# First norm and packings at the end of VectorE's step; second norm on GpSimd, in a patch embedding, attention and mixture kernel

### What is the reference?

```
h = patches(x) @ w.T + b                       # [64, 196, 128], K = 768
h = h + attention(layernorm(h), Wq, Wkv, Wo)   # 8 heads, over the 64 images, per place
z = layernorm(h)
ew = expert weights from top 2 of softmax(mean(z) @ router_w.T)   # per image
h = h + sum_e ew[e] * (gelu(z @ W1[e] + b1[e]) @ W2[e] + b2[e])   # 6 experts, F = 341
```

### Which lines change?

`h1` and its save semaphore get two buffers. VectorE's step no longer begins with packings: it masks, takes both maxima in a row, and only at its end packs all four halves of the duo n+3, does the Newton step of the norm and applies the first norm, one step earlier than before. GpSimd applies the second norm, after the two shifts and ahead of the two divisions. TensorE's `turn_both` is split: `z` is turned right behind the values, `z2` after the embedding of tile 0 and the turns of tile 1, and the embedding of tile 1 comes behind the first turn of the probabilities. ScalarE takes the first exponential earlier and the guess of the norm ahead of the last eviction. The diff leaves out the two save semaphores' creation and the waits for them at the stage's end.

```diff
         sm = sb("sm", [P, 2, HEADS, IMAGES], at=one)
         pe_ = sb("pe_", [P, 2, HEADS, IMAGES], at=one)
         pT = sb("pT", [P, 2, PAIRS, P], at=one)
-        h1 = sb("h1", [P, 2, D], at=one)
+        h1 = sb("h1", [P, 2, 2, D], at=one)
         z2 = sb("z2", [P, 2, D], at=one)
         smax = sb("smax", [P, 2, HEADS], at=one)
         ssum = sb("ssum", [P, 2, HEADS], at=one)
...
                 for a in range(2):
                     place = m.turn * (2 * GRID) + ((m.k // HALF_W * 2 + a) * GRID + m.k % HALF_W * 2)
                     sp.dma_start(h1_dram[:, bass.ds(place, 2), :],
-                                 h1[a * IMAGES:(a + 1) * IMAGES, :, :]).then_inc(h1_saved, 16)
+                                 h1[a * IMAGES:(a + 1) * IMAGES, m.k % 2, :, :]).then_inc(h1_saved[m.k % 2], 16)
 
             def next_strip(m):
                 return m.turn + (m.k // HALF_W + 1)
...
                                    sinv[:, e, :].unsqueeze(2).to_broadcast([P, HEADS, IMAGES]),
                                    ALU.mult).then_inc(p_ready, 1)
 
+            def finish_z2(last):
+
+                pool.wait_ge(newton, last.plus(1).count(3, 9))
+                pool.wait_ge(h1_done, last.count(2, 2))
+                until(pool, z2T_ready, last.count(1, 0))
+                for e in range(2):
+                    pool.tensor_scalar(z2[:, e, :], h1[:, last.k % 2, e, :], moments[:, 1, e, 0:1], rstd[:, 1, e:e + 1],
+                                       ALU.subtract, ALU.mult).then_inc(z2_ready, 1)
+
             def step(n):
                 if n.real():
                     shift(n, 0)
                     shift(n, 1)
+                if n.plus(-2).real():
+                    finish_z2(n.plus(-2))
+                if n.real():
                     divide(n, 0)
                     divide(n, 1)
             steps(pool, step)
...
                     take_x(emb, 0, 1)
                 if n.real():
                     take_vw(n, 1, 0)
+                    exponent(n, 0)
                     take_vw(n, 1, 1)
-                    exponent(n, 0)
                 if key.real():
                     take_z(key)
+                if n.real():
+                    exponent(n, 1)
                 if emb.real():
                     take_x(emb, 1, 0)
                     take_x(emb, 1, 1)
                 if n.real():
-                    exponent(n, 1)
                     take_vw(n, 0, 0)
                     take_vw(n, 0, 1)
                 if last.real():
...
                 if key.real():
                     for i in range(PAIRS):
                         take_kq(key, i)
+                if emb.real() or prev.real():
+                    guess_rstd(n)
                 if n.real():
                     take_p(n, 1)
-                if emb.real() or prev.real():
-                    guess_rstd(n)
 
             def step_and_split(n):
                 step(n)
...
                                        start=(k == 0), stop=(k == KT - 1))
                 mm.then_inc(proj_ready, 1)
 
-            def turn_both(n):
-
-                key, last = n.plus(1), n.plus(-2)
-                if n.real():
-                    pe.wait_ge(masked, n.count(2, 2))
-                if last.real():
-                    pe.wait_ge(z2_ready, last.count(2, 2))
-                    for e in range(2):
-                        mm = pe.transpose(z2_ps[:, e * P:(e + 1) * P], z2[:, e, :], ident[:, :])
-                    mm.then_inc(z2T_ready, 1)
-                if key.real():
-                    pe.wait_ge(z_ready, key.count(2, 2))
-                    for e in range(2):
-                        mm = pe.transpose(z_ps[:, e * P:(e + 1) * P], z[:, e, :], ident[:, :])
-                    mm.then_inc(zT_ready, 1)
+            def turn_z(n):
+
+                if n.plus(-1).real():
+                    pe.wait_ge(masked, n.count(2, 0))
+                pe.wait_ge(z_ready, n.count(2, 2))
+                for e in range(2):
+                    mm = pe.transpose(z_ps[:, e * P:(e + 1) * P], z[:, e, :], ident[:, :])
+                mm.then_inc(zT_ready, 1)
+
+            def turn_z2(n):
+
+                if n.plus(2).real():
+                    pe.wait_ge(masked, n.count(2, 6))
+                pe.wait_ge(z2_ready, n.count(2, 2))
+                for e in range(2):
+                    mm = pe.transpose(z2_ps[:, e * P:(e + 1) * P], z2[:, e, :], ident[:, :])
+                mm.then_inc(z2T_ready, 1)
 
             def keys(m, i):
 
...
                     for e in (1, 0):
                         for q in range(2):
                             values(n, e, q)
-                turn_both(n)
+                if key.real():
+                    turn_z(key)
                 if emb.real():
+                    project(emb, 0)
                     turn_x(emb, 1, 0)
                     turn_x(emb, 1, 1)
-                    project(emb, 0)
-                    project(emb, 1)
+                if last.real():
+                    turn_z2(last)
                 if n.real():
                     turn_p(n, 0)
+                if emb.real():
+                    project(emb, 1)
                 if key.real():
                     for i in range(PAIRS):
                         keys(key, i)
...
 
                 key, last = n.plus(1), n.plus(-2)
                 if key.real() or last.real():
+                    if n.plus(-3).real():
+                        dve.wait_ge(z2_ready, n.count(2, -4))
                     newton_step(n.plus(-1))
                 if key.real():
                     until(dve, zT_ready, key.count(1, 0))
                     for e in range(2):
                         norm_apply(0, e, h0[:, key.tile(e) % HALF_W, :], z[:, e, :], z_ready)
-
-            def finish_z2(last):
-
-                until(dve, z2T_ready, last.count(1, 0))
-                for e in range(2):
-                    norm_apply(1, e, h1[:, e, :], z2[:, e, :], z2_ready)
 
             def apply_mask(n, e):
 
...
 
                 if e == 0:
                     dve.wait_ge(pv_ready, m.count(2, 2))
-                    until(dve, h1_saved, m.count(32, 0))
-                    if not m.looped():
-                        until(dve, z2_ready, m.count(2, 0))
-                dve.tensor_tensor(h1[:, e, :], y_ps[:, e * D:(e + 1) * D], h0[:, m.tile(e) % HALF_W, :],
+                    until(dve, h1_saved[m.k % 2], m.k // 2 * 32)
+                    until(dve, z2_ready, m.count(2, -2))
+                dve.tensor_tensor(h1[:, m.k % 2, e, :], y_ps[:, e * D:(e + 1) * D], h0[:, m.tile(e) % HALF_W, :],
                                   ALU.add).then_inc(h1_done, 1)
 
             def add_bias(m, e):
...
 
             def step(n):
                 emb, key, prev = n.plus(2), n.plus(1), n.plus(-1)
-                if emb.real():
-                    pack(emb, 1, 0)
-                    pack(emb, 1, 1)
                 if n.real():
                     apply_mask(n, 0)
                     apply_mask(n, 1)
                     maximum(n, 0)
-                finish_z(n)
-                if n.real():
                     maximum(n, 1)
-                if n.plus(-2).real():
-                    finish_z2(n.plus(-2))
                 if prev.real():
                     add_attention(prev, 0)
                     add_attention(prev, 1)
                     for e in range(2):
                         dve.wait_ge(h1_done, prev.count(2, e + 1))
-                        dve.bn_stats(stats[:, 1, e, :], h1[:, e, :]).then_inc(stats_done[1], 1)
+                        dve.bn_stats(stats[:, 1, e, :], h1[:, prev.k % 2, e, :]).then_inc(stats_done[1], 1)
                 if n.real():
                     sum_and_invert(n, 0)
                 if key.real():
...
                     dve.tensor_tensor(zT_lo[:, :, :], z_ps[:, 0:2 * P].rearrange("p (a t) -> p a t", t=P),
                                       zT_hi[:, :, :].bitcast(F32), ALU.subtract).then_inc(zT_lo_done, 1)
                 if n.real():
+                    sum_and_invert(n, 1)
                     move_vw(n, 0)
                     move_vw(n, 1)
-                    sum_and_invert(n, 1)
-                if n.plus(3).real():
-                    pack(n.plus(3), 0, 0)
                 if emb.real():
                     add_bias(emb, 0)
                     add_bias(emb, 1)
...
                     dve.wait_ge(stats_done[0], emb.count(2, 2))
                 if prev.real():
                     dve.wait_ge(stats_done[1], prev.count(2, 2))
-                if n.plus(3).real():
-                    pack(n.plus(3), 0, 1)
+                    until(dve, z2_ready, prev.count(2, 0))
                 for which, m in ((1, prev), (0, emb)):
                     if m.real():
                         for e in range(2):
                             mom = dve.bn_aggr(moments[:, which, e, :], stats[:, which, e, :])
                 if emb.real() or prev.real():
                     mom.then_inc(moments_done, 1)
+                if n.plus(3).real():
```

(18 more changed lines are left out.)

### What does the profiler show before the change?

One profiled execution on the slowest core, in us unless ns is written; L12 is line 12 of the kernel. 1 busy time (PEld: TensorE's weight loads), 2 busy tenths in 40 slices (PEclk: granted clock), 3 DMA queues, 4 the chain that ended last, 5 costly groups with the idle time before them and its releaser, 6 DMA issues.

```text
span 1115.1 us, 29030 instructions
## 1 busy us (share of the span) xinstructions
PE 1021.8 (92%) x10475; PEld 937.3 (84%) x10475; DVE 862.9 (77%) x2325; ACT 785.3 (70%) x1624; POOL 232.9 (21%) x255
## 2 busy tenths in 40 slices
PE   3899999999999999999999999998499999999998
PEld 2888888888888888888888888887399999999997
DVE  1577777877778877778777888887768888888887
ACT  2577667676777667776676767667378888888885
POOL 2122222322223222223222232222300000000000
PEclk9999999999999999999999999999689999999999
DMA  9760625153333515260606060000001111111111
GB/s 183 146 110 11 106 44 77 31 91 65 52 60 61 89 30 83 36 110 11 105 12 110 11 110 11 7 11 11 25 15 44 44 44 43 43 43 43 43 44 46
DMA packets 114643, 63.10 MB, mean 57 GB/s; under 512 B 90939, under 2 KB 114264, under 8 KB 114520
## 3 DMA queue, kind: packets, MB, share of 16 engines
q1 hardware_dynamic: 114232, 60.98, 30.1%
q10 hardware_dynamic: 288, 0.46, 0.1%
HBM read 48.58 MB, written 12.85 MB: 55 GB/s over the span
## 4 chain that ended last, share of the span: by engine, by line
PE 70%; DVE 23%; issue 4%; SPq 1%; DMA 1%; ACT 0%; POOL 0%; DVEq 0%
PE bank L762 12%; PE bank L711 9%; PE bank L709 9%; PE bank L710 9%; DVE z L1013 8%; PE bank L749 6%; PE s_ps L819 5%; DVE smax L1054 5%; DVE newt L1005 5%; PE bank L827 4%; PE bank L940 4%; DVE sm L1048 3%; PE s_ps L711 2%; PE s_ps L709 2%; PE s_ps L710 2%
## 5 line engine op out<-in xcount | busy, mean ns | idle before, releaser
L565 ACT ACTIVATE vw<-bank 64x512 f32<-64x512 f32 x294 | 173.4, 590 | 136.8 <-PE bank L808 132.0
L660 ACT ACTIVATE g<-bank,b_col 128x392 f32<-128x392 f32 x256 | 150.6, 588 | 54.0 <-PE bank L711 44.8
L474 POOL TENSOR_TENSOR sm<-sm,smax 128x512 f32<-128x512 f32 x98 | 103.8, 1059 | 397.8 <-DVE smax L1054 397.8
L1048 DVE TENSOR_TENSOR sm<-s_ps,mask 128x512 f32<-128x512 f32 x98 | 63.2, 686 | 128.5 <-PE s_ps L819 128.5
L1242 DVE TENSOR_TENSOR g_lo<-g,g_hi 128x392 fp32r<-128x392 f32 x192 | 108.6, 566 | 54.6 <-ACT g_hi L668 51.9
L762 PE MATMUL bank<-twT,xT 128*128 128x128 f32 x1176 | 140.7, 277 | 0.0
L481 POOL TENSOR_TENSOR pe_<-pe_,sinv 128x512 f32<-128x512 f32 x98 | 102.4, 1045 | 176.9 <-DVE sinv L1068 176.9
L762 PEld LDWEIGHTS bank<-twT,xT 128*128 128x128 f32 x1176 | 136.6, 194 | 0.0
L575 ACT ACTIVATE qk<-bank 128x512 f32<-128x512 f32 x196 | 117.1, 598 | 27.2 <-PE bank L711 3.9
L709 PE MATMUL bank<-zT_hi,qk_hi 128*128 128x256 f32 x392 | 115.3, 294 | 0.0
L711 PE MATMUL bank<-zT_lo,qk_hi 128*128 128x256 f32 x392 | 111.2, 284 | 0.0
(11 more groups left out here) (148 smaller groups left out, 2367.3 us busy)
## 6 DMA issues: line engine op xcount, KB each, us to landing
xbuf<-in_x SPq DMA_DIRECT2D x84, 448.0 KB, 10.4
h_dram<-h SPq DMA_DIRECT2D x98, 64.0 KB, 2.1
h_in<-h_dram SPq DMA_DIRECT2D x64, 98.0 KB
out<-o_sb SPq DMA_DIRECT2D x64, 98.0 KB
w_raw<-in_L_ffn_W SPq DMA_DIRECT2D x2, 511.5 KB
w_raw<-in_L_ffn_W SPq DMA_DIRECT2D x2, 448.0 KB
tw_raw<-in_L_tok_w ACTq DMA_DIRECT2D x1, 384.0 KB, 3.4
wq_raw<-in_L_attn_Wq SPq DMA_DIRECT2D x1, 256.0 KB, 4.1
```

Of the source, the lines that this page charges most:

```text
L474: pool.tensor_tensor(sm[:, e, :, :], sm[:, e, :, :], smax[:, e, :].unsqueeze(2).to_broadcast([P, HEADS, IMAGES]), ALU.subtract).then_inc(s ...
L565: act.activation(vw[q * IMAGES:(q + 1) * IMAGES, e, a, :, :], vw_ps[e][q][a * IMAGES:(a + 1) * IMAGES, :].rearrange("p (t f) -> p t f", f= ...
L660: act.activation(g[:, ring(j, s, halves, 4), :], bank[ring(j, s, halves, 3)][:, 0:PT], ACT.Gelu, bias=b1_col[:, t:t + 1]).then_inc(gelu_do ...
```

### How fast was the old version?

| What | Number |
|---|---|
| median of three runs | 1118.09 us |
| the profiled execution's own time | 1116.81 us |
| its span | 1115.1 us |
| share of the span: TensorE / VectorE / ScalarE / GpSimd | 92% / 77% / 70% / 21% |
| TensorE busy from 301.57 to 316.94 us, one step | 14.34 of 15.37 us |
| VectorE, ScalarE and GpSimd busy in the same step | 12.10, 10.86, 4.21 us |
| granted TensorE clock from 45 to 760 us | 1.00 |
| chain that ended last | TensorE 70%, VectorE 23%, issue 4% |

### Did it help?

The edit saved 4.4% of the run time.

Four runs of the changed kernel took 1067.01 to 1071.36 us, median 1069.96 us; four of the kernel before, taken with them, had a median of 1118.36 us. The ratio is 0.9562, 95% interval 0.9539 to 0.9586. The profiled execution is the shortest of the four, 1067.01 us (span 1065.0 us).

A forecast was written before the change was run, and what follows sets the result against it. TensorE was taken to set the first stage's pace, idle once per step before turning the norms. Over 49 steps 48.9 us go and 2 us return: 1118.1 - 48.9 + 2 = 1071 us, range 1061 to 1089.

The forecast's parts named there:

- Both norms out of the chain: VectorE's chain behind the scores: taking both norms out removes the 1.03 us TensorE waits before turning them.
- GpSimd's norm fits before its turn: Second norm on GpSimd: at most 2.2 us, begun about 5.6 us into the step; TensorE asks at about 8.4 us.
- 1.03 us per step: TensorE's wait before the norms' turn goes, so a step falls from 15.37 us to about 14.35 us.
- Some 2 us for new waits: Added back to the forecast time for new short waits and the drain: some 2 us.
- The close limit: VectorE's guess, Newton step and first norm precede the mask, putting it some 0.3 us later, which earlier maxima absorb.
- The stretched operations: VectorE beside GpSimd's shifts: a Newton operation on 4 elements took 1.04 us, the second norm's two halves 1.32 us.

### Why was the prediction right in direction and size, and which of its steps failed?

The prediction was 1071 us, range 1061 to 1089 us; 1069.96 us was measured. The sum was close in part by luck, because two errors work against each other. The prediction took off 48.9 us, which is TensorE's 47 printed waits before the turn of the norms (47.8 and 1.1 us), and added 2 us for new waits. In the traces the 35 middle steps gave 42.8 us, where 1.03 us each would be 36.1 us; against that the ten late steps gave 6.8 instead of 10.3 us, and the first scores came 2.3 us later.

**The main cause.** In nearly every one of the 49 steps TensorE waited once, before it turned the two norms: 47.8 us in 46 waits, all released by VectorE. Moving only the Newton step and the first norm to the end of VectorE's step, one step ahead, with ScalarE's guess of the norm earlier, brought 1073.5 us, 45 of the 48 us. Adding the move of the packings brought 1070.9 us, as fast as the whole change. The whole change with only the first norm put back between the two maxima took 1117.2 us, a ratio of 0.9992 to the kernel before; that run kept the earlier guess, which by itself gained nothing there. The main cause is the first norm's place: it stood behind the scores and held the second maximum, and so the second norm, for which TensorE waited.

**Both norms out of the chain: half wrong.** The prediction put the gain down to taking both norms out of VectorE's chain behind the scores, the second by handing it to GpSimd. With the changed kernel's second norm back on VectorE the time was 1070.5 us. In the kernel with only the end of VectorE's step changed, the second norm took 1.70 us beside GpSimd's shifts and still ended 0.56 us before TensorE turned it, as the first norm no longer stood ahead of it. GpSimd takes 0.79 us for one half of it, VectorE 0.34 us undisturbed. The step that failed is the attribution: I took every operation of the old chain for a part of the gain, where shortening it by the first norm's part was enough.

**GpSimd's norm fits before its turn: right, by the split turn.** The prediction's estimate for the second norm on GpSimd was at most 2.2 us, ready before TensorE asks for it 8.4 us into the step. It took 1.56 us, ended 6.8 us in and was turned 8.1 us in. With its turn put back right behind the values, TensorE waited 0.95 us in each steady step and the kernel took 1132.9 us.

**1.03 us per step: mis-sized.** The prediction priced the wait at the idle time printed before the turn. The steady step fell by 1.22 us, from 15.37 to 14.15 us. The idle time printed before the turn counts from the modelled end of the last matmul of the values. Start to start, that matmul and the turn were 1.41 us apart and are now 0.23 us apart: 1.18 us. The Trainium skill, "Perfetto Trace Analysis", section "Tensor Engine Instruction (MATMUL, LD_WEIGHTS)", says that the profiler reports a matmul's start when it begins to read its operands and computes its end from the instruction's size. These rows agree with that: the values' matmuls last 0.39 us each in the profile and start 0.23 us apart. So the distance between starts is the one to price.

**Some 2 us for new waits: too small.** The prediction allowed 2 us for new short waits and the drain. The last steps carry an extra sum of 1.08 us on VectorE between two steps' work. Before, VectorE was idle for 2.74 us ahead of the mask, and still for 1.80 us in the steps with the sum, which cost nothing. Now norm and mask follow without a gap, and the ten late steps take 14.7 instead of 14.15 us. With the sums placed right behind VectorE's copies of the values (`move_vw`), these steps took 14.15 us again and the kernel 1062.3 us. Apart from this the first scores come 2.3 us later (45.98 against 43.66 us). That delay was not tried by itself; with only VectorE's end changed the first scores came at 44.05 us, so most of it goes with the other parts; which of them is open.

**The close limit: right that it is close, wrong that the mask slips.** The prediction put the mask 0.3 us later against the scores, because guess, Newton step and first norm now stand ahead of it. It starts 1.25 us behind the scores, 1.23 us before. Little or no slack is left, though: the sums in the late steps show it, and so do the packings where only the norm was moved (14.24 instead of 14.15 us per step).

**The stretched operations: seen rightly, but a part of the old chain only.** The prediction named operations of VectorE that take longer beside GpSimd's shifts. With the first norm put back between the maxima, a Newton operation on 4 elements again took 1.04 us, beginning 0.02 us behind GpSimd's shift of 1.05 us; at the end of the step the same operation took 0.17 us. The Trainium skill, "SBUF — State Buffer", section "Who interferes with whom", says that a VectorE instruction with two SBUF inputs contends with a GpSimd instruction that reads SBUF, that the shared ports are an exclusive lock, and that issue order decides who blocks. The trace agrees: the operation that began second took 1.04 against 0.17 us and ended with the shift.

### What carries over to other kernels?

When the pacing engine waits at one spot, look for the operation in the chain ahead of it whose inputs are ready a step earlier, and move that one alone first: here it gave 45 of 48 us, while the handover of the second norm to GpSimd gave nothing that can be told from zero and needed a reordering to be harmless. Price such a bubble from start to start of the matmuls around it. Then list what runs only in some steps: its cost was hidden by idle time that the move has used up, and putting it elsewhere was worth another 7.7 us (1069.96 to 1062.29 us), of which the traces place 5.9 us in the last eleven steps.

### What did the runs show of the hardware that was not expected?

In the changed kernel with both norms turned right behind the values, TensorE's waits of 0.95 us left the granted clock at 1.00 (step 15.33 us), while in its late steps, with waits of 1.94 us, the clock at first alternated: 1.00 over a step of 16.3 us, 0.90 over the next of 17.9 us; four of the ten were hit. A mean of 0.90 is a fifth of the step at 1.2 GHz and the rest at 2.4 GHz, so an estimate of the loss is 17.9 x 0.2 / 2 = 1.8 us, near the 1.6 us between the two steps. In these steps a wait cost more than its own length. Only steps with the longer waits were hit, but that the wait is the cause, and what decides which step is hit, was not tried.

One half of the second norm, 128 elements per partition, took 0.79 us on GpSimd, while its shift of 512 elements took 1.05 us: a quarter of the elements took three quarters of the time. The two are different operations, so how much of this is a fixed part is not shown.
